# Two PSUM banks kept over the stage barriers, the matrix loaded from another queue, and ScalarE taking off the rounding constant

## The diff under test

Two PSUM banks are allocated once, outside the stages, and given to sage0, attention, sage1 and the tail. With them, TensorE computes the first 24 matmuls of the attention's first keys at the end of sage0, and the tail's first unit (24 matmuls) at the end of sage1; every barrier stays where it was. The loads of the first two adjacency pairs move from GpSimd, where they came last, to SyncE, behind the stores of the first two steps of the last pair of heads. Three fills of the attention change places with neighbouring products. In the tail ScalarE subtracts the rounding constant in a second pass that writes bf16, and VectorE clamps the bf16 codes with both bounds in one operation; the turns of the last two codes come before the last two dense products.

```diff
@@ stage_sage0, TensorE, at the end
+            pe.wait_ge(next_ready, 1)
+            for k in range(KC):
+                out = ps_p[1][:, 0:WIDTH[0]]
+                pe.matmul(out, next_hi[:, k, :], xT_hi[:, k, cols(0)], start=(k == 0), stop=False)
+                pe.matmul(out, next_hi[:, k, :], xT_lo[:, k, cols(0)], start=False, stop=False)
+                pe.matmul(out, next_lo[:, k, :], xT_hi[:, k, cols(0)], start=False, stop=(k == KC - 1))
@@ stage_attention, SyncE
                 for s in (0, 1):
                     store(hp, s)
+            sp.wait_ge(z_done, HP * 2 * NT)
+            for i in range(ADJ_EARLY):
+                spread_dma(sp, adj[:, i, :, :].bitcast(F32), adj_dram[:, :, 2 * i * M:2 * (i + 1) * M], adj_in[i])
             for s in (2, 3, 4):
                 store(HP - 1, s)
@@ stage_attention, GpSimd
             for s in (2, 3, 4):
                 split_att(HP - 1, s)
-            pool.wait_ge(z_done, HP * 2 * NT)
-            pool.wait_ge(g_done["q"], HP * CT)
-            for i in range(ADJ_EARLY):
-                spread_dma(pool, adj[:, i, :, :].bitcast(F32), adj_dram[:, :, 2 * i * M:2 * (i + 1) * M], adj_in[i])
@@ stage_attention, TensorE
-                        elif s >= STEPS - EARLY:
+                        elif s > STEPS - EARLY:
                             fill(s - (STEPS - EARLY), 0, KC // 2)
...
                     elif s >= STEPS - EARLY:
+                        if s == STEPS - EARLY:
+                            fill(0, 0, KC // 2)
                         fill(s - (STEPS - EARLY), KC // 2, KC)
...
-            gemm("k", 0, 0, CT * KC, start_up=True)
+            pe.sem_inc(g_done["k"], 1)
+            gemm("k", 0, KC, (CT - 1) * KC, start_up=True)
...
+            fill(EARLY, 0, KC // 2)
             multiply(HP - 1, 3)
+            fill(EARLY, KC // 2, KC)
             multiply(HP - 1, 4)
-            for t in range(EARLY, FILL):
+            for t in range(EARLY + 1, FILL):
                 fill(t, 0, KC)
@@ stage_sage1, TensorE, at the end
+            pe.wait_ge(out_ready, 2)
+            pe.wait_ge(o_in, 64)
+            exact_product(pe, ps_p[0][0:M, :].rearrange("p (a n) -> p a n", n=PW),
+                          [(o_first[0][:, 0, k, :], o_first[0][:, 1, k, :], out_parts[:, :, 0, k, :], out_parts[:, :, 1, k, :])
+                           for k in range(KC)])
@@ stage_tail, TensorE
-            product(0, 0)
+            pe.sem_inc(x_done, 1)
             product(1, 0)
...
-            for u in (7, 8, 9):
-                turn_code(u, LAST_T)
-                second_dense(u)
+            turn_code(7, LAST_T)
+            second_dense(7)
+            turn_code(8, LAST_T)
+            turn_code(9, LAST_T)
+            second_dense(8)
+            second_dense(9)
@@ stage_tail, ScalarE
                 nc.scalar.activation(y[0:M, :], y[0:M, :], ACT.Copy, bias=ROUND,
-                                     scale=norm_x[0:M, t, 7:8]).then_inc(q_ready, 1)
+                                     scale=norm_x[0:M, t, 7:8]).then_inc(y_ready, 1)
+                act.wait_ge(y_ready, t + 1)
+                if t >= 2:
+                    act.wait_ge(turned, t - 1)
+                nc.scalar.activation(code[0:M, t % 2, :], y[0:M, :], ACT.Copy, bias=-ROUND).then_inc(q_ready, 1)
...
                 nc.scalar.activation(y2[0:M, u % 2, :], bank_s(u)[0:M, :], ACT.Copy, bias=ROUND,
                                      scale=unit[0:M, u, 2:3]).then_inc(y2_ready, 1)
+                act.wait_ge(y2_ready, u + 1)
+                if u >= 2:
+                    act.wait_ge(c_turned, u - 1)
+                nc.scalar.activation(code2[0:M, u % 2, :], y2[0:M, u % 2, :], ACT.Copy, bias=-ROUND).then_inc(q2_ready, 1)
@@ stage_tail, VectorE
-                link(nc.vector.tensor_scalar(y[0:M, :], y[0:M, :], ROUND, 127.0, ALU.subtract, ALU.min))
-                if t >= 2:
-                    dve.wait_ge(turned, t - 1)
-                nc.vector.tensor_scalar(code[0:M, t % 2, :], y[0:M, :], -128.0, None, ALU.max).then_inc(code_ready, 1)
-                dve.wait_ge(code_ready, t + 1)
+                nc.vector.tensor_scalar(code[0:M, t % 2, :], code[0:M, t % 2, :], 127.0, -128.0, ALU.min,
+                                        ALU.max).then_inc(code_ready, 1)
...
-                link(nc.vector.tensor_scalar(y2[0:M, u % 2, :], y2[0:M, u % 2, :], ROUND, 127.0, ALU.subtract, ALU.min))
-                if u >= 2:
-                    dve.wait_ge(c_turned, u - 1)
-                nc.vector.tensor_scalar(code2[0:M, u % 2, :], y2[0:M, u % 2, :], -128.0, None, ALU.max).then_inc(code2_ready, 1)
+                nc.vector.tensor_scalar(code2[0:M, u % 2, :], code2[0:M, u % 2, :], 127.0, -128.0, ALU.min,
+                                        ALU.max).then_inc(code2_ready, 1)
```

More of the change, by code:

```diff
@@ L733, in stage_sage0 @@
 def stage_sage0(nc, space, before, w_neigh, w_self, bias, ffn_w1T, ffn_w2T, xT_hi, xT_lo, adj, adj_dram, wide, inv_col,
-                ident, ones_r, unit_w, hT_hi_dram, hT_lo_dram, w1T_dram, w2T_dram, w_next):
+                ident, ones_r, unit_w, hT_hi_dram, hT_lo_dram, w1T_dram, w2T_dram, w_next, kept_banks):
     with ExitStack() as stack:
@@ L760, in stage_sage0 @@
         scale = space.sb("scale", [P, 2], F32)
-        ps_p = [m.bank(f"ps_p{i}") for i in range(2)]
+        ps_p = kept_banks
         ps_s = [m.bank(f"ps_s{t}") for t in range(CT)]
@@ L791, in stage_sage0 @@
         next_hi_ready = m.sem("next_hi_ready")
+        next_ready = m.sem("next_ready")
         f_in = m.sem("f_in")
@@ L1000, in _ @@
                     dve.wait_ge(next_hi_ready, 1)
-                    nc.vector.tensor_tensor(next_lo, next_raw, next_hi.bitcast(F32), ALU.subtract)
+                    nc.vector.tensor_tensor(next_lo, next_raw, next_hi.bitcast(F32), ALU.subtract).then_inc(next_ready, 1)
                     for t in range(CT):
@@ L1099, in stage_attention @@
                     hT_hi_dram, hT_lo_dram, next_raw, w_next, wn_hi, wn_lo, p_parts, v_out, h_out, k_first, adj,
-                    adj_dram):
+                    adj_dram, kept_banks):
     with ExitStack() as stack:
@@ L1132, in stage_attention @@
         att = space.sb("att", [P, PAIR], F32)
-        ps_g = [m.psum(f"ps_g{i}", [P, BANK]) for i in range(2)]
+        ps_g = kept_banks
         ps_z = [m.psum(f"ps_z{i}", [P, BANK]) for i in range(2)]
@@ L1713, in stage_sage1 @@
 def stage_sage1(nc, space, before, w_neigh, w_self, b_graph, b_out, x, w_out, hT_hi, hT_lo, inv_col, mid_dram, raw, w_hi, w_lo, adj,
-                adj_dram, att_out, adj_in, p_parts, oT_hi_dram, oT_lo_dram, out_parts, out_raw, o_first):
+                adj_dram, att_out, adj_in, p_parts, oT_hi_dram, oT_lo_dram, out_parts, out_raw, o_first, kept_banks):
     with ExitStack() as stack:
@@ L1956, in stage_tail @@
 def stage_tail(nc, codes, between, rest, before, w_out, mid_dram, oT_hi_dram, oT_lo_dram, conv_w, conv_b, w1T_dram, w2T_dram, out,
-               ident, ident_b, unit_w, w_parts, out_raw2, o, mid_out):
+               ident, ident_b, unit_w, w_parts, out_raw2, o, mid_out, kept_banks):
     with ExitStack() as stack:
@@ L1985, in stage_tail @@
         spare = rest.sb("spare", [P, 2], F32)
-        ps_x = [m.bank(f"ps_x{i}") for i in range(2)]
+        ps_x = kept_banks
         ps_h = [m.bank(f"ps_h{i}") for i in range(2)]
@@ L2003, in stage_tail @@
         scaled = m.sem("scaled")
+        y_ready = m.sem("y_ready")
         q_ready = m.sem("q_ready")
+        q2_ready = m.sem("q2_ready")
         code_ready = m.sem("code_ready")
@@ L2292, in steps @@
                 if u >= 2:
-                    act.wait_ge(code2_ready, u - 1)
+                    act.wait_ge(q2_ready, u - 1)
                 nc.scalar.activation(y2[0:M, u % 2, :], bank_s(u)[0:M, :], ACT.Copy, bias=ROUND,
                                      scale=unit[0:M, u, 2:3]).then_inc(y2_ready, 1)
+                act.wait_ge(y2_ready, u + 1)
+                if u >= 2:
+                    act.wait_ge(c_turned, u - 1)
+                nc.scalar.activation(code2[0:M, u % 2, :], y2[0:M, u % 2, :], ACT.Copy, bias=-ROUND).then_inc(q2_ready, 1)
             def keep_code(u):
@@ L2451, in codes2 @@
             def codes2(u):
-                dve.wait_ge(y2_ready, u + 1)
-                link(nc.vector.tensor_scalar(y2[0:M, u % 2, :], y2[0:M, u % 2, :], ROUND, 127.0, ALU.subtract, ALU.min))
-                if u >= 2:
-                    dve.wait_ge(c_turned, u - 1)
-                nc.vector.tensor_scalar(code2[0:M, u % 2, :], y2[0:M, u % 2, :], -128.0, None, ALU.max).then_inc(code2_ready, 1)
+                dve.wait_ge(q2_ready, u + 1)
+                nc.vector.tensor_scalar(code2[0:M, u % 2, :], code2[0:M, u % 2, :], 127.0, -128.0, ALU.min,
+                                        ALU.max).then_inc(code2_ready, 1)
             def result(u, i=0):
@@ L2533, in _, with program @@
             both_halves(9)
```

(14 more changed lines are left out.)

## The computation

```python
xn = _layernorm(x)
x = x + gnn(xn, src, dst, ...) + mix(xn[None], w_qkv, w_out, b_out, proj)[0]
x = x + ffn(_layernorm(x)[None], w1, conv_w, conv_b, w2)[0]

# gnn: two layers, a relu between them
h @ W_self + mean_over_edges(h) @ W_neigh + b
# mix: 16 heads, 256 features each
q, k = exp(z - max(z)) for z = q @ proj, k @ proj
out = (q @ (k.T @ v)) / (q @ sum(k) + 1e-6); out @ w_out + b_out
# ffn: codes of activations, ternary weights
act_quant(x) = clip(round(x * scale), -128, 127) / scale     # scale = 127 / max|x| of a row
bit_linear(w1) -> depthwise conv of width 3 -> silu -> bit_linear(w2)
```

## Baseline

| what | us |
| --- | --- |
| median of 3 runs (lowest, highest) | 1477.09 (1476.67, 1480.19) |
| the profiled execution: its time, its span | 1474.94, 1473.1 |
| TensorE busy | 1409.8 (96%) |
| VectorE busy | 753.0 (51%) |
| ScalarE busy | 605.8 (41%) |
| GpSimd busy | 311.5 (21%) |
| 950 to 960 us: TensorE busy | 8.37 of 10 |
| 1440 to 1450 us: TensorE, VectorE, ScalarE busy | 8.27, 8.15, 8.18 of 10 |
| 1460 to 1473 us: TensorE, VectorE, ScalarE busy | 4.68, 5.26, 1.74 of 13 |

### Its profile

The page is one execution under the profiler, slowest core; times in us unless marked ns, Lnnn a source line. Parts: engine busy times, 40 slices in busy tenths (PEclk is TensorE's granted clock), DMA queues, the critical chain, the costliest instruction groups (busy, mean ns, idle before and its releaser), DMA issues. The chain is left out here.

```text
span 1473.1 us, 25239 instructions
## 1 busy us (share of the span) xinstructions
PE 1409.8 (96%) x9776; PEld 1338.7 (91%) x9778; DVE 753.0 (51%) x1523; ACT 605.8 (41%) x1334; POOL 311.5 (21%) x349
## 2 busy tenths in 40 slices
PE   6999999999999899999999999859999999999996
PEld 5899999999999899999999999859999999977774
DVE  7687562131413366766766766612231223267787
ACT  3388421121322466766766766511111212214444
POOL 2011000000000337448358356220000000000012
PEclk9999999999999999999999999979999999999999
DMA  9241632232413502212212203666031222473313
GB/s 241 46 100 34 214 108 77 78 107 73 141 56 103 147 8 82 64 33 82 61 36 82 61 18 125 216 174 175 22 97 32 85 70 60 131 224 99 84 57 112
DMA packets 138930, 140.39 MB, mean 95 GB/s; under 512 B 41177, under 2 KB 126083, under 8 KB 138446
## 3 DMA queue, kind: packets, MB, share of 16 engines
q1 hardware_dynamic: 133707, 119.93, 27.7%
q0 software_dynamic: 5120, 19.06, 4.5%
HBM read 94.77 MB, written 44.19 MB: 94 GB/s over the span
## 5 line engine op out<-in xcount | busy, mean ns | idle before, releaser
L1335 ACT ACTIVATE att_feat<-att_ps_z,att_neg_max 125x256 f32<-125x256 f32 x320 | 132.9, 479 | 98.5 <-DVE att_neg_max L1457 52.3
L1457 DVE TENSOR_REDUCE att_neg_max<-att_ps_z 125x2 f32<-125x512 f32 x160 | 103.3, 683 | 55.1 <-PE att_ps_z L1582 54.1
L1278 POOL TENSOR_TENSOR att_k_lo<-att_feat,att_k_hi 125x512 fp32r<-125x512 f32 x80 | 108.4, 1373 | 5.2 <-ACT att_k_hi L1344 2.0
L1933 PE MATMUL sage_ps_a<-late_p,late_adj 125*125 125x256 f32 x400 | 96.5, 281 | 0.0
L1935 PE MATMUL sage_ps_a<-late_p,late_adj 125*125 125x256 f32 x400 | 96.4, 281 | 0.0
L1847 ACT ACTIVATE sage_mean<-sage_ps_a,all_inv_col 125x256 f32<-125x256 f32 x40 | 19.0, 476 | 183.0 <-PE sage_ps_a L1935 183.0
L144 PE MATMUL sage_ps_p<-late_wn_hi,turned_hi 128*125 128x256 f32 x272 | 77.4, 285 | 15.5 <-DVEq L1907 15.5
L144 PE MATMUL sage_ps_s<-late_ws_hi,turned_hi 128*125 128x256 f32 x320 | 90.0, 281 | 1.8 <-DVE sage_mid L1894 1.4
L144 PE MATMUL sage_ps_p<-graph_wide_hi,turned_hi 128*125 128x256 f32 x320 | 89.8, 281 | 0.7 <-PEq L157 0.7
L145 PE MATMUL sage_ps_p<-graph_wide_lo,turned_hi 128*125 128x256 f32 x320 | 89.8, 281 | 0.0
L145 PE MATMUL sage_ps_s<-late_ws_lo,turned_hi 128*125 128x256 f32 x320 | 89.8, 281 | 0.0
(11 more groups left out here) (334 smaller groups left out, 4500.8 us busy)
## 6 DMA issues: line engine op xcount, KB each, us to landing
sage_raw_f<-in_L_ffn_w SPq DMA_DIRECT2D x16, 512.0 KB, 4.1
adj_dram<-graph_adj SPq DMA_DIRECT2D x1, 5468.8 KB
late_adj<-adj_dram POOLq DMA_DIRECT2D x5, 1093.8 KB, 9.1
att_raw_v<-v SPq DMA_DIRECT2D x8, 625.0 KB
oT_hi<-att_att_hi SPq DMA_DIRECT2D x40, 125.0 KB, 1.7
oT_lo<-att_att_lo SPq DMA_DIRECT2D x40, 125.0 KB, 1.9
sage_x_in<-in_x SPq DMA_DIRECT2D x40, 125.0 KB
mid<-sage_mid SPq DMA_DIRECT2D x40, 125.0 KB
```

What stands on the lines that cost most here:

```text
L1278: nc.gpsimd.tensor_tensor(k_lo[0:M, t % 2, :], feat[0:M, t % 2, :], k_hi[0:M, t % 2, :].bitcast(F32), ALU.subtract).then_inc(k_ready, 1)
L1335: last = nc.scalar.activation(feat[0:M, t % 2, h * NF:(h + 1) * NF], ps_z[t % 2][0:M, h * NF:(h + 1) * NF], ACT.Exp, bias=neg_max[0:M, t % ...
L1457: nc.vector.tensor_reduce(neg_max[0:M, t % 2, :], ps_z[t % 2][0:M, :].rearrange("p (h f) -> p h f", h=2), AX_X, ALU.max, negate=True).then ...
L1933: pe.matmul(ps_a[t % 2][0:M, 0:PW], adj[0:M, t // 2, a, of(t)], p_hi[a], start=(a == 0), stop=False)
```

## Forecast, written ahead of the run

The prediction took TensorE, busy for 96% of the span, to bound the kernel, with gains mostly at stage boundaries. Its terms, 7 + 4 - 3 + 2 = 10 us gained, gave 1467 us, range 1460 to 1474.

## On the chip

New time over old: 1.0035, so close to no change.

The changed kernel takes 1483.16 us (median of 7 runs, 1482.47 to 1486.9) beside 1478.93 us of the kernel before in 7 runs. The ratio is 1.0035, with a 95% interval of 1.0024 to 1.0046: slower by about 5 us. The profiled execution of the changed kernel took 1482.57 us, its span 1480.7 us. That of before took 1474.94 us, less than any of these 7 runs of it, so the two spans differ by 7.6 us, more than the medians do.

A forecast was written before the change was run, and what follows sets the result against it.

The forecast's parts named there:

- about 3 us lost: Start of the last stage: TensorE will wait for the weight split tied to the held-back barrier, about 3 us lost.
- 3.5 us forecast: Last stage's start: products moved ahead hold the barrier back by about 3.5 us, as other engines already waited there.
- The attention's end (7 us forecast): Before the second graph stage: SyncE issues the matrix transfers, so the stage starts near 967 instead of 973.84, about 7 us gained.
- The attention's start (4 us forecast): Attention's start: 24 products ahead of the barrier fill TensorE's 4.2 us wait and avoid the low clock, 4 us gained.
- The codes and the last turns (2 us forecast): Last stage: VectorE's load falls, code latency stays about the same; with earlier last turns, 2 us gained.
- The slower outcome that I named: Near 1482 us: attention's end held as before, late weight split and ScalarE's passes costing about 3 us each; slower 0.05.

## Looking back

### Why the prediction was wrong

I had forecast 1467 us from four terms: 7 us gained at the attention's end, 4 gained at its start, 3 lost at the start of the tail, 2 gained in the tail's codes. The kernel became slower, 1483.16 us.

**The main cause** is the tail's first unit of 24 matmuls, moved ahead of the barrier. With this unit alone put back the kernel took 1473.0 us, a ratio of 0.9972 to the kernel before, where the whole change has 1.0035: the unit costs 9.3 us.

The failed step is the term "about 3 us lost" at the start of the tail. There GpSimd loads the last 1 MB panel of the projection's weights, ScalarE and VectorE split it, and only then does VectorE add the first unit and free its bank for TensorE. I had seen that the unit holds the barrier (3.5 us forecast; from the last aggregation matmul to the panel's issue it is 3.07 us before and 6.60 after, so 3.53 more), and that this panel would be waited for. I kept the panel's own duration fixed. It went from 5.95 to 12.4 us, because the late barrier also removed the order of the loads: before, SyncE's loads of node rows (1.5 MB) started 1.40 us after the panel, since SyncE was still waiting for a store; after, 0.39 us ahead of it. With the row loads held until the panel had landed it took 5.8 us, the barrier as late as ever. That shows that the rows ahead of it made it slow; why 1.40 us of head start is enough to avoid it, the traces do not show.

TensorE stood 12.1 us for that addition, and the low clock behind it (0.50 up to 1304 us) added some 1.6 us: from the third unit's first matmul to its addition it is 7.5 us, against 5.9 with the first unit put back. Holding the rows regained only about 3 us of the 9, because the rows themselves then came late: VectorE's second addition waited 5.50 us for its tile. How much of the rest is the held barrier was not measured by itself.

The Trainium skill, page "DMA: Bandwidth & Descriptors", section "Issuing engines are not separate DMA queues", says that transfers from different issuing engines run on the same 16 DMA engines and interleave. This case's traces agree: 12.4 us for GpSimd's panel behind SyncE's rows, 5.8 us without them.

**The attention's end (7 us forecast) was right in its direction and too large.** The stores of the attention's last steps queue behind the first two pairs of the adjacency matrix, which SyncE now issues, and the second graph stage was to start near 967 us instead of 973.84. In the changed kernel's profile it started at 967.36, so 6.5 us sooner; in four other profiles with this part unchanged it started at 968.24 to 971.38. That the first comes so near the forecast is partly luck. TensorE's wait there fell from 15.5 to between 10.1 and 10.6 us in all five, about 5 us, and with the tail's unit put back the whole kernel gained 4 us. That GpSimd's own transfers held the old barrier until they had landed is read from the trace alone (from 960 us to the stage's start at 973.84 hardly anything but the DMA engines worked, at 167 GB/s on average from 960 to 975); it was not tried by itself. At the end of that stage 5.6 us of the gain are left in the changed kernel's profile, 1.8 to 4.6 in the four others.

**The attention's start (4 us forecast) was wrong.** 24 matmuls of the first keys, moved ahead of the barrier, were to fill TensorE's wait of 4.2 us. But TensorE alone does not set when the stage gets going: GpSimd and VectorE wait for values and key weights whose loads are issued at the barrier; VectorE's first maximum came 19.4 us after the stage's first load before, 19.2 after. The wait mostly moved: after the change TensorE stands 1.2 us at the barrier and 2.4 us more until the keys are copied out of their bank. And the early matmuls hold that barrier by 1.7 us (first load at 481.39 and 483.05). With them put back the kernel took 1482.34 us, the same within the interval.

**The codes and the last turns (2 us forecast)** brought no gain that can be measured: with VectorE taking the rounding constant off again, in place of ScalarE's second pass, the kernel took 1483.4 us. The earlier last turns were not tried by themselves. The latency of a tile's codes did stay about equal, as forecast; the timeline rows of the changed kernel's first tile show how:

```profile
1314.04 1.15 ACT L2270 ACTIVATE tail_y<-tail_y,tail_norm_x 125x1024 f32<-125x1024 f32 x1 [3.35 <-DVE tail_norm_x L2438]
1315.22 1.06 ACT L2275 ACTIVATE tail_code<-tail_y 125x1024 bf16<-125x1024 f32 x1
```

```profile
1316.31 0.43 DVE L2443 TENSOR_SCALAR tail_code<-tail_code 125x1024 bf16<-125x1024 bf16 x1 [2.20 <-ACT tail_code L2275]
```

ScalarE's added pass of 1.06 us and VectorE's one of 0.43 replace two of 0.69 on VectorE. VectorE's load fell from 753.0 to 736.6 us, but through the middle of the tail TensorE is busy with products, and a lighter VectorE ends nothing sooner: from the third to the last addition the kernel before and the changed one need the same 131 us (1303.54 to 1434.66, 1308.60 to 1439.57). At the end of the tail ScalarE's added passes lengthen one wait of TensorE from 1.66 to 3.38 us; the profiles show 1 to 3 us lost there, which the timed runs do not confirm.

Added up as measured: about 5 us gained at the attention's end, nothing at its start, 9.3 lost at the start of the tail, nothing clear in the codes, so some 4 us lost, beside about 5 in the timed runs. The slower outcome that I named (near 1482 us) had the late weight split in it at 3 us, but also needed the attention's end to gain nothing and the codes to cost 3 us. That it comes near the measured time is luck: one term alone, three times its size, was enough.

### What to carry to other kernels

Filling an engine's wait ahead of a barrier pays only where that engine's work starts the next stage. If the stage starts with loads issued at the barrier, every microsecond that holds the barrier is added to them, so ask first who is last after the barrier, not who is idle before it.

A wait can keep two transfers apart without being meant to. Before removing one, look which loads it had put in order, and take no duration of a transfer over to a moment when others start with it.

### What was not expected of the hardware

One panel of 1 MB took 5.95 us to land (6.2 and 5.8 in two other kernels) where 1.5 MB of row loads followed its issue by 1.40 us or more, and 12.4 us (12.7 and 11.6 in two others) where they were issued 0.39 us ahead. A head start of under 2 us decided over 6 us.

After the same wait of 3.38 us near the end of the tail TensorE's next 32 matmuls took 6.33 us in one execution (granted clock 0.50, that is 1.2 GHz, in the windows view) and 3.58 us in another (1.00, that is 2.4 GHz); in two others it was 5.24 and 4.85 us. The first two:

```profile
1452.00:1456.00 4.00, 3.88 (x21) 2.96 (x22) 0.92 (x2) 2.42 (x5) 1.31 (x3) 0.50 0.42 127
```

```profile
1444.00:1448.00 4.00, 3.98 (x38) 3.61 (x39) 2.42 (x6) 2.98 (x6) 1.20 (x3) 1.00 0.42 130
```

The first row is of the changed kernel, the second of the one with the tail's first unit put back. A low clock seen in one profile is no measure of what it costs in the median.
